# A two-block attention and expert kernel: the second block's turns reordered into two chains one image apart, written out

### Which function is being tuned?

```python
x = x + _L1_conv_ref(_ln_c(x), Wq, bq, Wk, bk, Wv, bv, Wo, bo)   # attention within each row of 16 ("window")
t = _to_tokens(x)
t = t + _L1_ffn_ref(_ln_t(t), norm1_w, w_qkv, w_out, norm2_w, w_router, w_gate_up, w_down)

def _L1_ffn_ref(x, ...):
    h = x + attention(rms_norm(x, norm1_w), w_qkv, w_out)        # rotary, causal over the 256 tokens of an image
    moe_in = rms_norm(h, norm2_w).reshape(B * S, HID)
    return h + moe_ffn(moe_in, w_router, w_gate_up, w_down).reshape(B, S, HID)   # 16 experts, 2 for each token
```

### What was edited?

The loop over images of the second block becomes written-out turns. Turn i holds the window attention of image i+1 and then the causal attention of image i. The norms, the splits and the qkv projection that lead to the causal attention of image i+1 and to the window attention of image i+2 are issued inside the causal attention of image i or just ahead of it. The qkv projection of image i's causal attention, its rotation, its splits, and the sum of the first experts for image i+2 are issued inside the window attention of image i+1. The router of image i-1 moves into the causal attention of image i. Where both chains used one buffer they get their own (`u_all`, `qkv_c`, `xw`, `xcT`, `mT`, `mean_var_w`, `rstd_w`), and ScalarE copies the causal qkv out of its PSUM banks (`c_raw`). One scatter of dummy rows is gone. The diff, cut to its core (the removed bodies are the `c_body` functions above):

```diff
+C_ORDER = [("ln", 0), ("u", 0)]
+for _i in range(B):
+    C_ORDER += ([("h", _i - 1)] if _i else []) + ([("ln", _i + 1), ("u", _i + 1)] if _i + 1 < B else [])
+C_ORDER.append(("h", B - 1))
...
+        u_all = R[:, at:at + NT * C].rearrange("p (n c) -> p n c", n=NT)
+        at += NT * C
+        qkv_c = R[:, at:at + 2 * 18 * HD].rearrange("p (t c) -> p t c", t=2)
+        at += 2 * 18 * HD
+        xw = R[:, at:at + 2 * C].rearrange("p (t c) -> p t c", t=2)
+        at += 2 * C
+        xcT = R[:, at:at + KC * 2 * P].rearrange("p (k t) -> p k t", k=KC)[0:KP, :, :]
+        at += KC * 2 * P
+        mT = R[:, at:at + KC * 2 * P].rearrange("p (k t) -> p k t", k=KC)[0:KP, :, :]
...
+        def score_bank(a, u):
+            return ((M0, S0, S1) if a is CAUSAL else (S0, S1, M0))[u % 3]
...
-            turns_c(pool, c_body)
+            for i in range(-1, B):
+                if i >= 1:
+                    c_root("h", i - 1)
+                if i + 2 < B:
+                    w_root(i + 2)
+                if i + 3 < B:
+                    c_onehot(i + 3, 0)
+                if i + 1 < B:
+                    c_root("ln", i + 1)
+                    c_root("u", i + 1)
+                if i + 3 < B:
+                    c_onehot(i + 3, 1)
+                if i >= 1:
+                    c_scatter(i - 1)
+            c_root("h", B - 1)
+            c_scatter(B - 1)
...
+            def c_raw(m):
+                for t in range(2):
+                    await_(act, CAUSAL, "qkv", m, t + 1)
+                    nc.scalar.activation(qkv_c[:, t, :], OB[t][:, 0:18 * HD], ACT.Copy).then_inc(s("c_raw"), 1)
...
+            def normed(m):
+                dve.wait_ge(s("c_rstd"), nth("ln", m))
+                link(ln_apply(image_u(m), m))
+                u_ready()
+                link(nc.vector.tensor_tensor(image_x(m), image_x(m), image_u(m), ALU.add))
...
+            def c_window(i):
+                split = split_qk(CAUSAL, i, link) if i >= 0 else []
+                copies = qk_copies_dve(dve, CAUSAL, i) if i >= 0 else []
+                if i + 1 < B:
+                    run(qk_copies_dve(dve, WINDOW, i + 1)[2 if i >= 0 else 0:])
+                if i >= 1:
+                    causal_sums(i - 1)
+                if i + 1 == B:
+                    for t in range(2):
+                        rotate(i, t)
+                    m_rows(i - 1)
+                    run(split)
+                    run(copies)
+                    return
+                between = {k: [] for k in range(12)}
+                if i >= 0:
+                    between[1].append(lambda: rotate(i, 0))
+                    between[2].append(lambda: rotate(i, 1))
+                    for k, n in ((3, 0), (4, 1), (5, 2), (6, 3), (7, 4), (8, 5)):
+                        between[k].append(split[n])
+                if i >= 1:
+                    between[5].append(lambda: m_rows(i - 1))
+                if i + 2 < B:
+                    between[4].append(lambda: combine(i + 2))
+                    between[6].append(lambda: w_norm(i + 2))
+                between[8].append(lambda: add_bias(link, i + 1))
+                attention_dve(dve, WINDOW, i + 1, link, {k: lambda steps=steps: run(steps) for k, steps in between.items()})
+                run(copies)
+
+            def c_causal(i):
+                if i + 1 < B:
+                    await_(dve, WINDOW, "proj", i + 1, 1)
+                    link(nc.vector.tensor_tensor(image_x(i + 1), image_x(i + 1), two(T0[:, 0:2 * C]), ALU.add))
+                split, copies = [], []
+                if i + 2 < B:
+                    conv_qk_dve(dve, WINDOW, brow, i + 2)
+                    conv_v_dve(dve, WINDOW, brow, i + 2)
+                    split, copies = split_qk(WINDOW, i + 2, link), qk_copies_dve(dve, WINDOW, i + 2)
+                if i < 0:
+                    ln_stats(link, 0, s("c_var"))
+                    normed(0)
+                    rms(0, "u", 0, xn, "c_xn")
+                    run(split)
+                    run(copies[:2])
+                    return
+                between = {k: [] for k in range(12)}
+                if i + 1 < B:
+                    between[0].append(lambda: ln_stats(link, i + 1, s("c_var")))
+                    between[2].append(lambda: normed(i + 1))
+                    between[4].append(lambda: rms(0, "u", i + 1, xn, "c_xn"))
+                for k, n in ((5, 0), (6, 1), (7, 2), (8, 3), (9, 4), (10, 5)):
+                    between[k] += split[n:n + 1]
+                if i >= 1:
+                    m = i - 1
+                    between[3].append(lambda: highest_logit(m))
+                    between[5].append(lambda: probabilities(m))
+                    between[6].append(highest)
+                    between[7].append(strike)
+                    between[8].append(lambda: masks(m))
+                    between[8].append(lambda: earlier(m))
+                    between[9].append(lambda: weights(m))
+                    between[11].append(lambda: sorted_rows(m))
+                attention_dve(dve, CAUSAL, i, link, {k: lambda steps=steps: run(steps) for k, steps in between.items()})
+                run(copies[:2])
+            combine(0)
+            w_norm(0)
...
-            turns_c(dve, c_body)
+            for i in range(-1, B):
+                c_window(i)
+                c_causal(i)
+            causal_sums(B - 1)
+            m_rows(B - 1)
...
+            def causal_qkv(m):
+                pe.wait_ge(s("c_xTc"), m + 1)
+                if m + 1 < B:
+                    await_(pe, WINDOW, "qkTa", m + 1, 3)
+                    await_(pe, WINDOW, "qkTd", m + 1, 3)
+                for t in range(2):
+                    for k in range(KC):
+                        ins = nc.tensor.matmul(OB[t][:, 0:18 * HD], xcT[:, k, t * P:(t + 1) * P], wqkvf[:, k, :],
+                                               start=(k == 0), stop=(k == KC - 1))
+                    ins.then_inc(psem("qkv", CAUSAL), 1)
...
+            def c_window(i):
+                if i + 1 == B:
+                    causal_qkv(i)
+                    m_head(i - 1)
+                    transpose_qk(pe, CAUSAL, i, n1=3)
+                    return
+                if i >= 2:
+                    pe.wait_ge(s("c_slots"), i - 1)
+                extra = {}
+                n = 2 * NPAIR // 4
+
+                def piece(k):
+                    if k == 0 and i >= 0:
+                        causal_qkv(i)
+                    if i + 2 < B:
+                        c_comb(i + 2, k * n, (k + 1) * n)
+                for k in range(4):
+                    extra[k] = lambda k=k: piece(k)
+                if i + 2 < B:
+                    extra[(6, "transposed")] = lambda: w_head(i + 2)
+                if i >= 1:
+                    extra[(7, "transposed")] = lambda: m_head(i - 1)
+
+                def free(n):
+                    if n == 0 and i + 2 < B:
+                        pe.wait_ge(s("w_xTc"), i + 3)
+                if i >= 0:
+                    extra["weighted"] = lambda: transpose_qk(pe, CAUSAL, i, free, n1=3)
+                attention_pe(pe, WINDOW, i + 1, extra)
+                project(pe, WINDOW, wproj, i + 1)
+
+            def c_causal(i):
+                if i >= 0:
+                    transpose_qk(pe, CAUSAL, i, n0=3)
+                if i + 2 < B:
+                    pe.wait_ge(s("w_xTc"), i + 3)
+                    if i >= 0:
+                        await_(pe, CAUSAL, "qkTa", i, 2)
+                    conv_qk_pe(pe, WINDOW, headT, wqkv, i + 2)
+                    if i >= 0:
+                        await_(pe, CAUSAL, "qkTa", i, 3)
+                    conv_v_pe(pe, WINDOW, headT, wqkv, i + 2)
+                if i < 0:
+                    c_head(0)
+                    transpose_qk(pe, WINDOW, 1)
+                    return
+                extra = {}
+                if i >= 1:
+                    extra[1] = lambda: logits(i - 1)
+                    extra[(10, "transposed")] = lambda: ranks(i - 1)
+                if i + 1 < B:
+                    extra[(9, "transposed")] = lambda: c_head(i + 1)
+                if i + 2 < B:
+                    extra["weighted"] = lambda: transpose_qk(pe, WINDOW, i + 2, n1=4)
+                attention_pe(pe, CAUSAL, i, extra)
+                project(pe, CAUSAL, wof, i)
+                if i + 2 < B:
+                    transpose_qk(pe, WINDOW, i + 2, n0=4)
...
-            turns_c(pe, c_body)
+            for i in range(-1, B):
+                c_window(i)
+                c_causal(i)
+            m_head(B - 1)
+            logits(B - 1)
+            ranks(B - 1)
...
```

More of the change, by code:

```diff
@@ L424, in build @@
             psem(n)
-        for n in ("qkv", "read"):
-            psem(n, CAUSAL)
+        psem("qkv", CAUSAL)
         block = ctx.enter_context(nc.Block())
@@ L588, in pv @@
                     await_(pe, a, "v", i, 1)
+                if b == 0 and a is CAUSAL and i + 2 < B:
+                    await_(pe, WINDOW, "v", i + 2, 1)
```

(155 more changed lines are left out.)

386 lines of the change are left out of this document (113 added, 273 removed).

### Where does the old version spend its time?

The page is one execution under the profiler, slowest core; times in us unless marked ns, Lnnn a source line. Parts: engine busy times, 40 slices in busy tenths (PEclk is TensorE's granted clock), DMA queues, the critical chain, the costliest instruction groups (busy, mean ns, idle before and its releaser), DMA issues.

```text
span 1312.6 us, 27217 instructions
## 1 busy us (share of the span) xinstructions
PE 1043.5 (80%) x9541; PEld 805.9 (61%) x9573; DVE 747.4 (57%) x2308; ACT 481.1 (37%) x1205; POOL 347.6 (26%) x581
## 2 busy tenths in 40 slices
PE   4899999999987997767777787878767563999992
PEld 3676677677765555646556565656545353888882
DVE  6677668668643443437676767666666644233334
ACT  2454354355342221314454545454535341121120
POOL 0000000000003700683544444444530101233322
PEclk8999999999988999779999999999999775999997
DMA  9044044144229993000000000000000005888885
GB/s 343 13 137 136 3 134 136 33 103 136 59 76 248 372 423 126 0 17 1 15 2 16 0 16 0 16 0 16 0 17 1 17 0 191 270 304 279 281 306 165
DMA packets 69203, 144.73 MB, mean 110 GB/s; under 512 B 4960, under 2 KB 55424, under 8 KB 66848
## 3 DMA queue, kind: packets, MB, share of 16 engines
q1 hardware_dynamic: 64352, 132.76, 30.6%
q0 software_dynamic: 4800, 11.32, 2.6%
HBM read 97.22 MB, written 46.83 MB: 110 GB/s over the span
## 4 chain that ended last, share of the span: by engine, by line
issue 33%; PE 27%; POOL 17%; DVE 12%; ACT 5%; DMA 5%; POOLq 1%; DVEq 0%; ACTq 0%; SPq 0%
POOL R L1010 10%; PE bank L1659 4%; DMA R<-in_ffn_gu 3%; PE bank L577 2%; PE bank L1687 2%; POOL rstd L971 2%; POOL sorted_x L1031 2%; PE bank L595 2%; DVE neg_max L673 2%; PE bank L637 2%; POOL token_y L1058 1%; ACT R L702 1%; PE bank L1796 1%; PE bank L536 1%; PE bank L1746 1%
## 5 line engine op out<-in xcount | busy, mean ns | idle before, releaser
L702 ACT ACTIVATE R<-bank,neg_max 128x128 f32<-128x128 f32 (+2 forms) x576 | 187.6, 410 | 78.1 <-DVE neg_max L673 77.5
L1010 POOL TENSOR_SCALAR R<-cf,ids_rel 128x128 bf16<-128x128 f32 x288 | 187.1, 667 | 0.1
L970 POOL TENSOR_TENSOR rstd<-mean_var,cf 128x2 f32<-128x2 f32 x32 | 6.2, 195 | 612.7 <-DVE mean_var L840 612.4
L673 DVE TENSOR_REDUCE neg_max<-bank 128x2 f32<-128x352 f32 (+2 forms) x216 | 130.1, 611 | 53.5 <-PE bank L560 44.2
L577 PE MATMUL bank<-cf,R 128*128 128x128 f32 x864 | 134.3, 278 | 21.2 <-ACT R L702 12.4
L577 PEld LDWEIGHTS bank<-cf,R 128*128 128x128 f32 x864 | 93.7, 141 | 40.0 <-ACT R L702 13.3
L724 ACT ACTIVATE R<-bank 128x1024 bf16<-128x1024 bf16 x72 | 70.2, 1017 | 106.5 <-PE bank L536 106.5
L1659 PE MATMUL bank<-R 64*116 64x256 f32 (+1 forms) x512 | 97.4, 398 | 0.0
L1574 DVE TENSOR_TENSOR R<-R,bank 128x384 f32<-128x384 f32 x48 | 26.6, 555 | 108.1 <-ACT R L1154 105.4
L1882 PE MATMUL bank<-xsT,R 128*128 128x128 f32 x576 | 75.9, 285 | 13.1 <-DMA R<-in_ffn_w 11.4
L536 PE MATMUL bank<-cb,R 128*128 128x128 bf16 x1008 | 67.5, 230 | 21.8 <-DVE R L521 21.8
(11 more groups left out here) (251 smaller groups left out, 1954.9 us busy)
## 6 DMA issues: line engine op xcount, KB each, us to landing
R<-in_ffn_w SPq DMA_DIRECT2D x48, 864.0 KB, 6.3
sorted_x<-cmp SPq DMA_DIRECT2D x8, 4128.0 KB, 16.9
R<-in_ffn_gu SPq DMA_DIRECT2D x16, 1392.0 KB, 21.3
R<-in_ffn_dn SPq DMA_DIRECT2D x16, 768.0 KB, 18.6
xs_words<-sorted_x SPq DMA_DIRECT2D x48, 129.0 KB, 2.8
R<-token_y SPq DMA_DIRECT2D x8, 384.0 KB, 6.8
rows<-R SPq DMA_DIRECT2D x8, 224.0 KB, 2.2
out_x<-x_all SPq DMA_DIRECT2D x16, 96.0 KB, 2.4
```

Of the source, the lines that this page charges most:

```text
L673: nc.vector.tensor_reduce(neg_max[:, u % 4, 0:g], score_bank(u)[:, 0:g * kw].rearrange("p (g k) -> p g k", g=g), AX, ALU.max, negate=True) ...
L702: ins = nc.scalar.activation(probs[:, u % 3, g * kw:(g + 1) * kw], score_bank(u)[:, g * kw:(g + 1) * kw], ACT.Exp, bias=neg_max[:, u % 4, ...
L1010: ins = nc.gpsimd.tensor_scalar(comb_s[:, t, j, :], cst("iota_tok"), ids_rel[:, j:j + 1], None, ALU.is_equal)
```

### How fast was the old version?

| | us |
|---|---|
| time before, median of 3 runs (1317.98 to 1321.25) | 1318.56 |
| the profiled execution's own time | 1314.41 |
| its span | 1312.6 |
| TensorE matmul busy | 1043.5 (80% of the span) |
| VectorE busy | 747.4 (57%) |
| ScalarE busy | 481.1 (37%) |
| GpSimd busy | 347.6 (26%) |

### What was predicted before the run?

The prediction took a dependency chain, with no engine full, to bound the second block: 20 us less gap, attentions stretched from 33.8 to 44, so 10 less in each of seven turns; 1318.6 - 70 is about 1248 us, range 1212 to 1282.

### Faster or slower?

The kernel needs nearly the same time, 0.4% less.

The changed kernel takes 1312.47 us (median of 20 runs) beside 1317.35 us before (20 runs): ratio 0.996, with an interval of 0.9943 to 0.9977. That is 0.4% faster, where 5.3% was forecast. The profiled execution's span fell from 1312.6 to 1303.7 us, by 8.9 us where the medians differ by 4.9: the profiled execution of the changed kernel (1305.51 us) is the second fastest of its 20.

A forecast was written before the change was run, and what follows sets the result against it.

The forecast's parts named there:

- a turn of 54 us: Second block: one turn, from one causal attention to the next, falls from 63.8 us to 54, 10 less.
- The overlap itself: Second block: one image's chain runs inside the other's attention, giving back 20 us a turn before the attentions stretch.
- the 29.9 us between two attentions: Gaps of 8.1 and 21.8 us in a turn, with norms, projection, rotation and splits; about 10 us should stay.
- How far the attentions stretch: Both attentions of a turn grow from 33.8 to 44 us, as VectorE takes the moved work between their steps.
- the 87%: VectorE's assumed filling of the two attentions: some 38 of its 43.4 us a turn, in 44 us.
- The strongest reason that the forecast gave against itself: In-order helpers wait inside attentions, above all norms behind GpSimd's 10.6 us batches; about 1328 us, chance of slower 0.07.
- The ends: Second block: the first and last image keep their serial ends; the expert stage behind simply starts earlier.

### Why was the prediction wrong?

The forecast was 1248 us: a turn of 54 us instead of 63.8, seven of them, and the ends as before. Measured are 1312.47 against 1317.35 us, ratio 0.996 (0.9943 to 0.9977). The main cause is TensorE's in-order queue in the window attention: the moved sum and projection stand in it ahead of the attention's own steps, and so does a wait for the norm of another image. The window attention went from 13.6 to 28.3 us and the causal one from 20.2 to 25.2, together 19.7 us more in the turn that was traced, where the shorter gaps gave 15.5.

**The overlap itself, right in kind.** The forecast said that the 29.9 us between two attentions would mostly go. They fell to 14.4 us; 10 had been forecast, so this term was 4.4 us too small.

**How far the attentions stretch, the step that failed.** The forecast counted only VectorE's moved work and had both attentions at 44 us in all. They take 53.5. The amount of VectorE's work was right: 38 us of it were to lie in the two attentions, and 37.2 do. That VectorE would be busy for 87% of them rested on no row (before, it was 79% of the causal and 73% of the window attention), and there was no term for TensorE's queue. In the causal attention VectorE is busy for 83%, near the forecast; in the window attention for 58%. There TensorE now has the other chain's qkv projection (2.2 us) and the first experts' sum (8.6 us) in its queue, in blocks of 2.1 us ahead of the scores and transposes that the softmax waits for. It also waits there 4.2 us for a norm of the image after the next, and the last transposes of the attention stand behind this wait although their data are ready 2.2 us before it ends. VectorE, which was to be the limit, idles 11.9 of 28.3 us: with 4.4 us of extra additions for it in each of seven window attentions the kernel took 1316.84 us, ratio 0.9969 (0.9953 to 0.9984) to the kernel before beside 0.996 without them, about 1 us more where 31 were added. But it has a part in the wait for the norm, which ends when VectorE, working without a pause for 6 us by then, comes to it.

**The cause tried by taking it away.** With 84 of the 96 matmuls of the sum left out in each turn the changed kernel took 1286.36 us, 0.9755 (0.9699 to 0.9811) of the kernel before. With the transposes that wait for the norm issued behind the last ones of the attention, all else the same, it took 1292.68 us, 0.9783 (0.9737 to 0.9829). With both it took 1262.28 us, 0.9551 (0.9504 to 0.9598), and a turn of 58.0 us on average instead of 66.3; the two attentions took 43.7 us, near the 44 of the forecast. So what was missing is a term for TensorE's queue, about 8 us a turn. That the attentions come so near 44 is in part luck, since the 87% had no row behind it and this run leaves work out; it is no kernel to be had, and the move of the transposes alone is. The 5 us by which the causal attention grew stay in this run too, and no run tried their cause: VectorE's moved work and the lower clock (22.9 us in the one turn at 1.00, 25.2 at 0.88) both remain possible.

**Why the old place was free.** Before, the sum stood in the gap between the attentions, where TensorE waited for VectorE's rotation and splits: it ended at 660.70 us and the last split at 660.51. The same 84 matmuls left out of the kernel before made it not faster but slower, 1338.1 us, ratio 1.0155 (1.0103 to 1.0208). The change emptied the gap that hid them and put them in the path.

**The clock.** The forecast had no term for it. TensorE's granted clock over the window attention is 0.82 to 0.94 in the six turns, where it was 0.95 to 1.00, and over the causal attention 0.88 in the turn shown, where it was 1.00. After the 4.2 us of waiting, four transposes of the probabilities took 1.12 us instead of 0.66; at the end of the causal attention 32 transposes take 3.59 us, where before they took 1.96, behind several waits of about 1 us. The Trainium skill, "TensorE: Matmul & The Clock Gate", section "HAM oscillation — how this bites in real kernels", tells of a kernel in which a wait for DMA behind each burst of matmuls puts the engine back to its throttled clock, so that the next burst starts slow; the trace agrees for a wait for VectorE, with 1.12 against 0.66 us. It does not follow every wait: in the kernel with the moved transposes four of them took 0.66 us in one turn and 1.12 in the next, behind the same wait of 2.62 us. Cutting the sum gave 27 us and not the 48 to 67 expected: the wait for the norm stayed at 3.57 us, and the granted clock of the window attention went further down, to 0.80, with TensorE idle for 8.5 us there instead of 5.8. How much each of the two took isn't shown.

**The strongest reason that the forecast gave against itself, right in kind.** It named helpers that wait inside an attention, but on the wrong engine: norms whose root stands behind GpSimd's one-hot batches. In the turn looked at, the root in the window attention starts 0.1 us after the statistics end. The wait that counts is TensorE's for the norm, which VectorE computes 2.0 us after that root is there.

**The ends.** They were forecast as unchanged, and in the two traces they hold the whole gain. The second window attention begins 37.1 us earlier, mostly because no causal attention stands ahead of it; the stretch behind the last window attention is 19.3 us longer because one more causal attention lies there; and the six turns between lose 1.45 us each: 37.1 - 19.3 - 8.7 = 9.1 us, beside the 8.9 us by which the span got shorter. Writing out the loop alone, in the kernel before, measured 1319.66 us, ratio 0.9986 (0.9964 to 1.0008): no gain that can be told from nothing.

### What carries over to other kernels?

When work is moved from a gap into a busy stage, add it up for every engine whose queue it enters, not only for the one that looked fullest; an engine that was idle in the gap did other work there for nothing, and in the new place that work stands between steps of the chain. In an in-order queue, put an instruction that waits for another chain behind the ones whose data are ready: that one move gave 1.8% here. Read the granted clock of each stage before and after.

### What did the runs show of the hardware?

Taking matmuls away made a kernel slower. With 84 matmuls fewer in each of six turns of the kernel before, the work of the gap behind the window attention ran at a granted clock of 0.67 to 0.73 instead of 1.00; eight matmuls of a projection took 4.21 instead of 2.21 us, 30 transposes 3.38 instead of 1.85, and the kernel lost 1.55% (1.03 to 2.08%). The unchanged kernel shows it too, in its last two gaps, which have no such matmuls: 24.7 and 25.2 us at 0.80 and 0.59, beside 21.85 us at 1.00 in the five gaps ahead of them that have them. The work that filled TensorE's waits paid for itself through the clock. That is what the two levels of 1.2 and 2.4 GHz look like in these rows: the same instructions at close to twice the time, after TensorE had waited. It is no guarantee: in one execution of the kernel before with its loop written out, the slowest of ten, four of the five gaps ran at about 0.86 with all the matmuls in place.
